# Ten transposes of the identity by TensorE ahead of the first tile's transposes

### What is the reference?

```python
x = x + _L0_xattn_ref(_layernorm(x, axis=-1), ctx_2048, mask_BxS2_bk0)      # softmax over 1601 masked scores
x = x + _L0_ffn_ref(_layernorm(x, axis=-1), Wr, Wg, Wu, Wd)                  # 8 experts, the top 2 of each token
x = x + _L1_xattn_ref(_layernorm(x, axis=-1), W_qkv, W_o, beta_q, beta_k,
                      gate, log_tau, ctx_2048, ctx_2048, 54)                 # softmax over the 54 highest scores
x = x + _L1_ffn_ref(_layernorm(x, axis=-1), w1, w2)                          # quantized to ints, gelu between
```

### What does the change do?

A step `warm.0` is put in the list after `norm.1.0` and before `xT.1.0`. Only TensorE has instructions for it: ten transposes of the 128 x 128 identity into the PSUM bank `GU0`, which the kernel does not use until the expert matmuls. Nothing waits for them and nothing reads what they write. All other steps stay in their order (the list is only wrapped anew).

```diff
+WARM = 10
...
-ldx.0 stats.1.0 aggr.1.0 var.1.0 rstd.1.0 norm.1.0 xT.1.0 xTe.1.0 ldx.2 ldk.1.0.3 ldk.1.0.1 s1.0.1 ldk.1.0.2 s1.0.2
+ldx.0 stats.1.0 aggr.1.0 var.1.0 rstd.1.0 norm.1.0 warm.0 xT.1.0 xTe.1.0 ldx.2 ldk.1.0.3 ldk.1.0.1 s1.0.1 ldk.1.0.2
+s1.0.2 mask.0 ldx.3 ldx.1 ldk.1.0.0 ldv.1.0.0 fixed stats.1.2 stats.1.1 s1e.0.1 ldv.1.0.1 s1.0.0 s1e.0.2 s1e.0.0
...
+                elif op == "warm":
+                    for _ in range(WARM):
+                        pe.transpose(GU_bank[0][:, 0:P], ident[:, :], ident[:, :])
```

More of the change, by code:

```diff
@@ L69 @@
 NHID, NPT, NXGT = 3, 3, 2
+WARM = 10
 N_CONSTS = 12 + E + NTM + max(GT) + len(GROUPS)
 ORDER = """
-ldx.0 stats.1.0 aggr.1.0 var.1.0 rstd.1.0 norm.1.0 xT.1.0 xTe.1.0 ldx.2 ldk.1.0.3 ldk.1.0.1 s1.0.1 ldk.1.0.2 s1.0.2
-mask.0 ldx.3 ldx.1 ldk.1.0.0 ldv.1.0.0 fixed stats.1.2 stats.1.1 s1e.0.1 ldv.1.0.1 s1.0.0 s1e.0.2 s1e.0.0 s1.0.3
-aggr.1.1 var.1.1 stats.1.3 s1.1.2 s1e.0.3 rstd.1.1 aggr.1.2 max1.0 norm.1.1 ldv.1.0.3 ldv.1.0.2 s1e.1.2 s1.1.1 s1e.1.1
-exp1.0 aggr.1.3 var.1.3 s1.1.0 ldk.1.1.0 pT.1.0.0 s1e.1.0 ldk.1.1.1 s1.1.3 s1e.1.3 pTe.1.0.0 ldk.1.1.3 xT.1.1 pT.1.0.1
@@ new lines @@
+s1.0.2 mask.0 ldx.3 ldx.1 ldk.1.0.0 ldv.1.0.0 fixed stats.1.2 stats.1.1 s1e.0.1 ldv.1.0.1 s1.0.0 s1e.0.2 s1e.0.0
+s1.0.3 aggr.1.1 var.1.1 stats.1.3 s1.1.2 s1e.0.3 rstd.1.1 aggr.1.2 max1.0 norm.1.1 ldv.1.0.3 ldv.1.0.2 s1e.1.2 s1.1.1
+s1e.1.1 exp1.0 aggr.1.3 var.1.3 s1.1.0 ldk.1.1.0 pT.1.0.0 s1e.1.0 ldk.1.1.1 s1.1.3 s1e.1.3 pTe.1.0.0 ldk.1.1.3 xT.1.1
+pT.1.0.1 ldk.1.1.2 ldk.3.0.1 xTe.1.1 max1.1 exp1.1 pvm.1.0.0 var.1.2 rstd.1.2 pTe.1.0.1 s1.2.0 mask.1 pT.1.0.2
+pTe.1.0.2 pvm.1.0.1 s1.2.2 pT.1.0.3 s1e.2.0 wload.1 r1.0 pTe.1.0.3 pvm.1.0.2 norm.1.2 s1e.2.2 pT.1.1.0 s1.2.3 pT.1.1.1
@@ new lines @@
+pvm.1.0.3 x1.0 pTe.1.1.0 s1e.2.3 s1.2.1 pTe.1.1.1 rstd.1.3 s1e.2.1 s1.3.1 pvm.1.1.0 max1.2 exp1.2 pT.1.1.2 s1.3.2
+pTe.1.1.2 pT.1.1.3 wqa.1 ldk.1.2.2 s1e.3.1 s1e.3.2 ldk.1.2.1 pvm.1.1.1 pT.1.2.0 pvm.1.1.2 ldv.1.1.0 pTe.1.1.3
+pvm.1.1.3 pTe.1.2.0 s1.3.0 x1.1 s1.3.3 s1e.3.0 ldv.1.1.1 pT.1.2.1 stats.2.0 aggr.2.0 wqs.1 s1e.3.3 ldk.1.2.3 xT.1.2
+xTe.1.2 pvm.1.2.0 pTe.1.2.1 wqb.1 mask.2 ldk.1.2.0 ldv.1.1.2 pT.1.2.2 ldv.1.1.3 zero ldv.3.0.1 pT.1.2.3 s1.4.1
+pTe.1.2.3 var.2.0 max1.3 rstd.2.0 s1.4.2 exp1.3 wload.2 r1.1 pTe.1.2.2 pvm.1.2.1 s1e.4.1 pvm.1.2.2 s1e.4.2 norm.2.0
@@ L88 @@
+pT.1.3.0 pTe.1.3.0 pvm.1.2.3 pT.1.3.1 pTe.1.3.1 s1.4.0 pT.1.3.2 s1e.4.0 s1.4.3 x1.2 pvm.1.3.0 s1e.4.3 pTe.1.3.2 max1.4
+pT.1.3.3 pTe.1.3.3 xT.2.0 pvm.1.3.1 ldv.1.2.0 wqa.2 coef_e exp1.4 ldk.3.0.3 pvm.1.3.2 ldv.1.2.1 pvm.1.3.3 s1.5.3 x1.3
+s1.5.1 xTe.2.0 ldv.3.0.3 ldv.3.0.0 norm.1.3 pT.1.4.0 ldk.3.0.0 ldv.1.2.3 stats.2.1 s1e.5.3 s1.5.0 pTe.1.4.0 ldk.1.3.3
 router.0 pT.1.4.1 pTe.1.4.1 ldv.1.2.2 ldk.3.0.2 ldk.1.3.1 aggr.2.1 s1e.5.1 var.2.1 rstd.2.1 norm.2.1 rt1.0 xT.2.1
```

### What does the profiler show before the change?

The page is one execution under the profiler, slowest core; times in us unless marked ns, Lnnn a source line. Parts: engine busy times, 40 slices in busy tenths (PEclk is TensorE's granted clock), DMA queues, the critical chain, the costliest instruction groups (busy, mean ns, idle before and its releaser), DMA issues.

```text
span 410.8 us, 6772 instructions
## 1 busy us (share of the span) xinstructions
PE 354.3 (86%) x2108; PEld 283.7 (69%) x2114; DVE 285.6 (70%) x698; ACT 188.1 (46%) x355; POOL 70.8 (17%) x151
## 2 busy tenths in 40 slices
PE   2999999999999899887999989968986587577985
PEld 1577777777888898554877878855764265566873
DVE  2513553626212226799994999599999999999956
ACT  1354344522357623233438454523555453753493
POOL 3010000070000007270122203461000011100010
PEclk9999999999999999999899999989998989596999
DMA  7862798986998854275787998650535001080201
GB/s 235 278 217 108 229 344 282 328 271 206 312 302 268 265 180 119 87 247 184 220 273 239 284 330 270 201 175 14 176 108 194 6 20 52 0 258 6 73 26 53
DMA packets 70811, 76.41 MB, mean 186 GB/s; under 512 B 5356, under 2 KB 69496, under 8 KB 70776
## 3 DMA queue, kind: packets, MB, share of 16 engines
q1 hardware_dynamic: 65912, 67.80, 51.5%
q10 hardware_dynamic: 3328, 3.97, 3.0%
q0 software_dynamic: 1536, 4.20, 3.0%
HBM read 66.91 MB, written 9.04 MB: 185 GB/s over the span
## 4 chain that ended last, share of the span: by engine, by line
PE 50%; DVE 23%; DMA 10%; issue 8%; SPq 4%; POOL 3%; ACT 1%; POOLq 0%; DVEq 0%; ACTq 0%
PE S L939 13%; PE A L966 10%; PE GU L1022 9%; DVE cand_h L1305 4%; PE O L1032 4%; PE A L970 4%; PE T L953 4%; DVE fold L1317 3%; DVE cand_l L1312 3%; DMA yg<-ys,idx_u 3%; DMA wg_ring<-Wu 2%; DVE fold L1322 2%; DMA xg<-xs 2%; DVE row L1341 2%; DMA ys<-y_sb 2%
## 5 line engine op out<-in xcount | busy, mean ns | idle before, releaser
L1022 PE MATMUL GU<-xgT,wg_ring 128*128 128x128 f32 x480 | 60.4, 281 | 4.4 <-DMA wg_ring<-Wu 2.8
L1022 PEld LDWEIGHTS GU<-xgT,wg_ring 128*128 128x128 f32 x480 | 57.7, 195 | 9.1 <-issue 6.8
L970 PEld LDWEIGHTS A<-pT,v_sb 128*128 128x128 f32 (+1 forms) x416 | 51.5, 200 | 4.3 <-issue 2.6
L692 ACT ACTIVATE pT<-T 128x512 f32<-128x512 f32 (+1 forms) x64 | 32.4, 512 | 48.2 <-PE T L953 42.9
L1305 DVE MAX8 cand_h<-fold 128x8 f32<-128x801 f32 x56 | 54.4, 981 | 0.1
L970 PE MATMUL A<-pT,v_sb 128*128 128x128 f32 (+1 forms) x416 | 53.2, 284 | 1.0 <-ACT pT L692 0.7
L939 PE MATMUL S<-k_sb,qT 128*128 128x400 f32 (+2 forms) x128 | 48.7, 521 | 3.9 <-issue 1.7
L939 PE MATMUL S<-k_sb,xT 128*128 128x400 f32 (+2 forms) x128 | 49.3, 524 | 0.8 <-ACT xT L677 0.8
L966 PE MATMUL A<-v_sb,pT 128*128 128x256 f32 (+1 forms) x208 | 48.5, 380 | 0.0
L1317 DVE MATCH_REPLACE8 fold<-cand_h,fold 128x801 f32<-128x801 f32 x48 | 46.8, 977 | 0.0
L953 PE MATMUL T<-ident,row 128*128 128x128 f32 (+1 forms) x208 | 34.0, 285 | 13.5 <-ACT pT L692 8.1
(11 more groups left out here) (163 smaller groups left out, 495.4 us busy)
## 6 DMA issues: line engine op xcount, KB each, us to landing
v_sb<-ctx SPq DMA_DIRECT2D x36, 512.0 KB, 5.4
wg_ring<-Wg SPq DMA_DIRECT2D x30, 256.0 KB, 3.4
wg_ring<-Wu SPq DMA_DIRECT2D x30, 256.0 KB, 4.4
wd_ring<-Wd SPq DMA_DIRECT2D x30, 256.0 KB, 4.0
k_sb<-ctxT SPq DMA_DIRECT2D x16, 400.0 KB, 5.4
xg<-xs SPq DMA_DIRECT2D x30, 128.0 KB, 3.7
ys<-y_sb SPq DMA_DIRECT2D x30, 128.0 KB, 3.8
k_sb<-ctxT SPq DMA_DIRECT2D x8, 402.0 KB, 5.3
```

Source lines behind the costliest of these rows:

```text
L692: act.activation(pT[0:r, i % NPT, :, :].rearrange("p a s -> p (a s)")[:, 0:w], t_bank("pT", *key)[0:r, 0:w], ACT.Copy).then_inc(pTe_done, 1)
L970: mm = pe.matmul(A_bank[:, o * P:(o + 1) * P], v[0:r, a, o * P:(o + 1) * P], pT[0:r, j, a, :], start=m == 0 and o == 0, stop=m == NMC - 1 ...
L1022: mm = pe.matmul(gu_bank(*key)[:, a * F + f * P:a * F + (f + 1) * P], wg_ring[:, w % NWG, a, k, f * P:(f + 1) * P], cols[:, k, :], start=k ...
```

### How fast was the old version?

| what | value |
|---|---|
| time, median of 3 runs | 411.66 us (411.27 to 412.34) |
| span of the profiled execution | 410.8 us |
| its busy time: PE / PE weight loads / DVE / ACT / POOL | 354.3 / 283.7 / 285.6 / 188.1 / 70.8 us |
| the chain that ended last, by engine | PE 50%, DVE 23%, DMA 10%, issue 8% |
| granted TensorE clock, all stretches between 0 and 80 us | 1.00 |
| PE busy, 0 to 6 us / 6 to 10 us / 10 to 80 us | 0.00 / 1.99 / all but the shortest gaps |

### What happened to the run time?

Run time went down by 0.65%.

The kernel with the ten transposes takes 409.52 us (median of 22 runs, 404.54 to 414.58), the kernel before 410.75 us in the same comparison (22 runs, 407.66 to 414.42). The ratio is 0.9935 with a 95% interval of 0.9911 to 0.9959: faster by 0.65%. That ratio leaves out six slower runs of the changed kernel and one of the kernel before, so it is larger than the difference of the two medians, 1.23 us or 0.3%; over all 22 runs of each the means differ by 1.8 us, with a standard error of 0.6. The profiled execution of the changed kernel spans 409.1 us.

The account below looks back on a forecast made before the run. TensorE was taken to bound the early kernel, up to about 98 us, with the first drain limiting the gain to 1.4 us; less 0.1 us for small later waits, this gave 410.4 us, range 409.4 to 411.8.

Parts of the forecast that it names:

- If the clock rises 3 us earlier too: First scores: clock rises near 11.6 us, so the second score step ends near 13.1 us instead of 14.6.
- the strongest way to the other side: Gaps keep the clock low; one or two score steps 1.34 us longer each, up to 413.0 us; slower by over 0.3%: 0.07.
- They cost nothing: Before the normalized rows arrive at 7.23 us: ten transposes run from 4.2 to about 6.9 us, delaying nothing.
- Time saved early should survive: Up to about 98 us the chain that ended last is nearly all TensorE, so early savings should last.
- The bound by the first drain: Third score step needs the bank freed at 13.16 us; starts about 13.25 against 14.66 us, 1.4 us won at most.

Follow-up runs that it names:

- ten transposes with padding: Two kernels: the ten transposes plus 474 or 442 satisfied waits on TensorE, against the kernel before; 409.09 us (0.9971) and 409.52 us (0.9982).
- The first padded kernel: Ten transposes plus 474 satisfied waits over TensorE's steps of the first 60 us or so, against the kernel before; 409.09 us against 410.96, ratio 0.9971.

### Why was the prediction wrong?

The forecast was 410.4 us, 1.3 us or 0.3% faster, and the direction was right. The reason was not, and the size was half of the 0.65% that the ratio gives. That the plain medians lie 1.23 us apart, near the forecast, is luck.

The main cause of the measured outcome is the length of the ten transposes in TensorE's program, not their work. With 38 satisfied waits in their place, which add the same 19 instructions and no work for the array, the kernel took 407.94 us against 410.96, a ratio of 0.9908 (0.9874 to 0.9941); with the ten transposes it is 0.9935 (0.9911 to 0.9959). By which of the shifted packets the length acts is argued below and not fully shown.

- **"If the clock rises 3 us earlier too."** This is the step that failed: the prediction took it that starting TensorE's work 3 us earlier brings the clock up earlier. The work did start 3 us earlier, at 4.24 us, but the loads of weights stayed 0.66 us apart up to 13.13 us, which is the lower of the two clock levels. A kernel cut after the first attention took 52.46 us without and 52.55 us with the transposes. Between the transposes and the scores TensorE is idle for 0.52 and 0.78 us. With twelve transposes ahead and four more behind the first real ones, those gaps are nearly gone and the clock rose at 9.3 to 9.5 us. The prediction named these gaps, as the strongest way to the other side, and the clock did stay low. But the time was then to rise, to up to 413.0 us; it fell, for the reason below.
- **"They cost nothing."** For TensorE's time this holds: they ended at 6.63 us, and the next work came at 7.15. But they make TensorE's program 19 instructions longer, and the program comes over the DMA engines in packets of 16 KB, 18 of them in the run. The forecast had the transfer of the program in no term. The Trainium skill, page "Runtime: NRT & Kernel Launch", section "Instruction fetch mechanics", says that an engine's program is refilled in blocks of 16 KiB, or 256 instructions, and that crossing a boundary is mostly hidden. The trace agrees on the block, with 18 packets for 0.29 MB; for the engine's own issue nothing here speaks against the second half, but for the other users of the DMA engines it does not hold at this place.
- **What moved.** Before the change, such a packet travelled from 190.68 to 192.30 us, amid the first load of gathered rows of the second expert group, which follows the scatter of the tokens' rows and for which TensorE waited. The load took 3.82 us, against 2.11 us after the change, where the packet came at 177.48 us. In the profile of the kernel before, TensorE's clock then fell and the first expert step took 3.20 us instead of 2.02. With the 38 satisfied waits, again 19 instructions, put behind this place, and none ahead, the packet stood among these loads again, the second of them took 3.37 us, and the kernel was not measurably faster than before (0.9977, 0.9938 to 1.0016).
- **"Time saved early should survive."** It can: with the gaps filled the lead over the kernel before was 1.09 us at 31 us and 1.12 us at 205 us. With the ten transposes alone the lead of 0.65 us, which came from the chance moment of the rise, was gone by 168 us.
- **The bound by the first drain.** The prediction let the third score step start at 13.25 us, when VectorE has drained the first bank, instead of 14.66 us: 1.4 us won at most. With the gaps filled, and so the clock up, that step started at 13.26 us, behind the drain: the bound holds. But in the kernel before it began at 14.46 us by its first matmul record. The prediction had reckoned back from the end of the scores, 21.36 us, by 20 spacings of 0.335 us, and the last record runs 0.50 us. So 1.20 us were won at that place, and 1.09 us were left at 21 us, because the step's first record, started after the wait, took 0.44 us to the next one instead of 0.335.

What stays open is the share of that one packet. The kernels whose packet stood clear of the scatter and the load had ratios of 0.9935 (ten transposes), 0.9955 (gaps filled) and 0.9908 (waits alone); those with it in the scatter or a load had 0.9971 and 0.9982 (ten transposes with padding) and 0.9977 (waits behind the place). That order fits, but the intervals overlap, and over all runs it is less clear: the means lie 1.8, 2.5 and 3.0 us below the kernel before for the first three and 1.9, 1.0 and 0.8 us for the others, with standard errors of 0.5 to 0.7 us. The first padded kernel thus gains as much as the ten transposes alone, although its packet stands in the scatter. All later packets move as well with 19 instructions ahead of them, and the part that they have in the gain was not taken apart. A kernel with the ten transposes and the packet in that load was aimed at twice, by padding, and not reached.

### What carries over to other kernels?

A change that adds or removes instructions also shifts where an engine's program is fetched, and a fetch of 16 KB can stand in front of a small load for which everything waits; look for the line of the instruction queue in the stretch that got faster or slower before the change itself is given the credit. A control that adds as many instructions without the work tells the two apart. Warming TensorE up pays here only if it stays busy until the real work begins, and then no more than the next wait lets through.

### What did the runs show of the hardware that was not expected?

One packet of 16 KB of program took 0.9 to 1.6 us at this place (over the seven whole kernels half of such packets took under 1.0 us, the longest 2.8). With it in the way a load of 128 KB took 3.4 to 3.8 us instead of 2.1, in two profiles, and a scatter 6.2 us to its last landing instead of 4.9 to 5.6, in two others. The granted clock reads 1.00 in the profile while TensorE still runs at half rate: its record begins only with the first rise (14.34 us in the kernel before), so the spacing of the weight loads, 0.67 or 0.335 us, has to be read instead. The Trainium skill, page "TensorE: Matmul & The Clock Gate", section "What's actually happening", says that the reduced clock is the default and that activity lifts it; the traces agree, with the first scores at 0.67 us in all profiles but those with the gaps filled. The moment of the rise lay between 12.4 and 15.2 us in the profiles without that filling, whether the transposes were there or not.
